# Layer 0 of a two-layer cross-attention and expert kernel: smaller loads, a folded router and moved casts

## The chip, the cores and the metric

The program runs on all 8 cores of one Trainium2 chip. Each core computes 128 of the 1024 tokens, with all 6404 context rows and all weights of its own; the cores don't talk to each other. The metric is the device time in microseconds of the slowest core. Before the change it is 391.93 us, the median of 3 runs (391.52 to 392.47).

## What is computed

Two layers, each a cross attention and a block of experts, each on a layer norm of x and added to x. Layer 0's "attention" is linear in the mean of the context:

```python
# layer 0, cross attention: x1 = layernorm(x), x2 = context (6404 x 128)
part1 = einsum('bld,ed->ble', x1, W[:, :128])
part2 = einsum('bld,ed->be', x2, W[:, 128:]) / x2.shape[1]      # the mean of the context
x = x + part1 + part2[:, None, :] + b
# layer 0, experts: 8 of them, 128 -> 512 -> 128; xn = layernorm(x)
wg_n = wg / max(norm(wg, axis=1), 1e-4)
logits = (xn @ w_red) @ wg_n.T                                  # w_red 128 x 16, wg 8 x 16
gates = softmax(logits); idx = argmax(gates)
h = gelu(einsum('td,edf->etf', xn, w1) + b1)
x = x + (h @ w2 + b2)[idx] * gates[idx]
# layer 1: attention with 16 heads of 64 over the 6404 context rows, then a shared and 8 routed GEGLU experts
```

## The kernel before, in words

Four blocks run one after the other: the constants (with the first loads on SyncE's queue), `layer0_block`, `attention_block` and `layer1_experts_block`. A block ends when every engine has ended its part, and only then does the next start. Within a block each engine has a list of instructions in a fixed order, and the engines wait for each other by semaphores; there is no planner. All loads are issued by SyncE in the order of `FirstLoads.start` and `FirstLoads.go_on` and are worked off in that order by the core's 16 DMA engines.

The context comes twice: transposed (`ctxT`, 128 features by 6528 keys, fp32, 3.34 MB) in 8 pieces, and by tiles of 128 keys (`ctx_tiles`) in 8 pieces. For each transposed piece ScalarE makes a fp16 high half (L319), GpSimd the fp16 rest (L311), and VectorE a sum over the keys (L406). When all pieces are summed, VectorE reduces the sums (L407) and spreads the mean to 128 equal rows (L408); TensorE multiplies them by the second half of W (L349) on top of the first half (L346). Between these it runs warming matmuls (`keep_warm`, L99), which compute nothing that is used. VectorE has added the bias in the meantime (L410) and prepared the router's norm (L412, L413); then it adds the linear result (L415) and the layer norm follows (L115 to L120, transposed by TensorE at L138, copied at L130).

The router has two matmuls in a row: the reduction by `w_red` (L357), a copy (L427), and the product with the normalized `wg` (L384). VectorE makes the gates of it (L429 to L437, L144 to L148). The experts: `up(e)` is four matmuls (L366), Gelu with bias b1 by ScalarE (L336), `down(e)` four matmuls (L377), added with the gate by VectorE (L446). The profile records each fp32 matmul as two. The gates are turned (L389) behind `down(0)` for the bias b2 (L394, L441). After the additions of experts 5 and 6 VectorE also casts two pieces of the tiled context to fp16 each (L451, `CTX_HIGH_AFTER`); GpSimd casts the other four in the attention block (L812), and makes the low halves of all eight (L818). At its end ScalarE loads the table for the next block (L339). The attention block starts on GpSimd with a clearing (L793) and the spread of the key biases (L797), which waits for the query loads, then a product with the value bias (L801); on VectorE with a layer norm. Its first score matmul is L588.

## Time and profile before

| | |
|---|---|
| Median of the runs | 391.93 us (391.52 to 392.47) |
| The profiled execution's own time | 391.24 us |
| Its span on the slowest core, core 7 | 389.4 us, from the first to the last instruction |
| Spans of the 8 cores | 383.5 to 389.4 us |
| Busy on core 7 | PE 355.4 us (91%), DVE 305.0, ACT 262.6, POOL 237.1 |
| Loaded | 21.09 MB, nearly all in the first 49 us and two later stretches |

PE is TensorE, PEld its weight loads, DVE VectorE, ACT ScalarE, POOL GpSimd, SP SyncE. The busy shares are those of the whole span, most of which is the attention of layer 1. Layer 0 ends at about 48 us, and there the shares say little: which wait ends last at each step is to be read from the timeline, instruction by instruction.

### The profile page before, as it was taken

How to read it: one execution, taken by the hardware profiler on the slowest of the kernel's cores; microseconds unless marked ns; L12 is line 12 of the kernel's file. 1: busy time of each engine (PE TensorE's matmuls, PEld its weight loads, DVE VectorE, ACT ScalarE, POOL GpSimd, SP SyncE). 2: the span in 40 equal slices, each digit the busy share in tenths (PEclk: the TensorE clock that was granted, in tenths of full speed). 3: DMA queues.
4: the chain of work that ended last, by engine and by line, in shares of the span. 5: the costliest groups of instructions: out<-in, count | busy, mean ns of one | idle time of the engine just before them, and what ended most of it. 6: DMA issues, size and time to landing. Idle time of an engine off the chain costs nothing. (4 is left out here: it accounts for less than half of the span.)

```text
span 389.4 us, 10429 instructions; the slowest of 8 cores (383.5 to 389.4 us)
## 1 busy us (share of the span) xinstructions
PE 355.4 (91%) x4462; PEld 328.7 (84%) x4462; DVE 305.0 (78%) x418; ACT 262.6 (67%) x351; POOL 237.1 (61%) x151
## 2 busy tenths in 40 slices
PE   0469999987999999999999999999999996798997
PEld 0459887766999999999999999999999995797897
DVE  4473447789899989988998899799889979694553
ACT  3336667767777867777787787777768876596221
POOL 2740099004766767877778788667767767775710
PEclk9977999999999999999999999999999999899999
DMA  7999700600000000000000000000000007500000
GB/s 174 271 325 319 279 5 0 244 0 3 2 2 2 2 3 2 2 2 3 2 2 2 2 2 3 2 3 2 3 2 2 0 3 244 243 2 3 3 2 7
DMA packets 6125, 21.09 MB, mean 54 GB/s; under 512 B 1464, under 2 KB 2112, under 8 KB 5696
## 3 DMA queue, kind: packets, MB, share of 16 engines
q1 hardware_dynamic: 6080, 20.43, 16.0%
q8 instruction: 35, 0.57, 0.6%
q14 instruction: 10, 0.08, 0.1%
HBM read 20.36 MB, written 0.07 MB: 52 GB/s over the span
## 5 line engine op out<-in xcount | busy, mean ns | idle before, releaser
L823 POOL TENSOR_TENSOR score_ring<-score_ring 128x1024 f16<-128x1024 f32 (+1 forms) x100 | 185.8, 1864 | 94.3 <-ACT score_ring L717 94.3
L613 PE MATMUL pv<-ctx_h,score_ring 128*128 128x129 f16 x816 | 144.9, 222 | 6.5 <-POOL score_ring L823 6.3
L615 PE MATMUL pv<-ctx_h,score_ring 128*128 128x129 f16 x816 | 145.0, 221 | 0.0
L614 PE MATMUL pv<-ctx_l,score_ring 128*128 128x128 f16 x816 | 144.9, 220 | 0.0
L907 DVE TENSOR_TENSOR score_ring<-score_ring,side 128x1024 f32<-128x1024 f32 (+1 forms) x104 | 123.1, 1191 | 3.8 <-PE side L629 3.8
L707 ACT ACTIVATE score_ring<-scores 128x1024 f32<-128x1024 f32 (+1 forms) x91 | 91.7, 1008 | 44.9 <-issue 28.4
L717 ACT ACTIVATE score_ring<-score_ring 128x1024 f32<-128x1024 f32 (+1 forms) x104 | 107.3, 1037 | 20.9 <-DVE score_ring L907 19.8
L588 PE MATMUL scores<-region 128*128 128x256 f16 x408 | 111.2, 273 | 2.4 <-DVE running_max L865 1.5
L865 DVE TENSOR_TENSOR running_max<-scores,running_max 128x1024 f32<-128x1024 f32 x77 | 94.1, 1221 | 22.3 <-ACT score_ring L707 21.5
L592 PE MATMUL scores<-region 128*128 128x256 f16 x408 | 111.2, 273 | 0.0
L589 PE MATMUL scores<-region 128*128 128x256 f16 x408 | 111.2, 273 | 0.0
L613 PEld LDWEIGHTS pv<-ctx_h,score_ring 128*128 128x128 bf16 x816 | 80.1, 98 | 9.5 <-ACT score_ring L717 4.7
L614 PEld LDWEIGHTS pv<-ctx_l,score_ring 128*128 128x128 bf16 x816 | 80.6, 99 | 0.9
L615 PEld LDWEIGHTS pv<-ctx_h,score_ring 128*128 128x128 f16 x816 | 80.1, 98 | 0.0
L588 PEld LDWEIGHTS scores<-region 128*128 128x128 f16 x408 | 40.5, 99 | 7.4 <-DVE running_max L865 2.4
L592 PEld LDWEIGHTS scores<-region 128*128 128x128 f16 x408 | 39.9, 98 | 4.6
L589 PEld LDWEIGHTS scores<-region 128*128 128x128 f16 x408 | 39.9, 98 | 3.5
L311 POOL TENSOR_TENSOR region<-score_ring,region 128x896 f16<-128x896 f32 (+4 forms) x8 | 13.6, 1733 | 8.8 <-ACT region L319 8.8
L854 DVE TENSOR_TENSOR running_max<-scores,running_max 128x512 f32<-128x512 f32 x22 | 15.0, 692 | 4.1 <-ACT score_ring L699 4.1
L699 ACT ACTIVATE score_ring<-scores 128x512 f32<-128x512 f32 (+1 forms) x26 | 15.2, 590 | 3.0 <-PE scores L592 2.2
L1066 ACT ACTIVATE score_ring<-up_ps 128x512 f32<-128x512 f32 x9 | 5.4, 598 | 15.1 <-PE up_ps L1038 15.1
L793 POOL MEMSET bk_pairs<- 128x16 f32 x1 | 0.1, 112 | 24.3 <-POOLq L278 24.3
(180 smaller groups left out, 381.4 us busy)
## 6 DMA issues: line engine op xcount, KB each, us to landing
ctx_raw<-in_up SPq DMA_DIRECT2D x1, 2304.0 KB, 9.9
region<-in_gate SPq DMA_DIRECT2D x1, 2304.0 KB, 10.3
region<-in_down SPq DMA_DIRECT2D x1, 2304.0 KB, 15.0
score_ring<-in_up SPq DMA_DIRECT2D x4, 512.0 KB, 12.0
score_ring<-in_down SPq DMA_DIRECT2D x4, 512.0 KB, 13.1
ctx_raw<-in_ctx_tiles SPq DMA_DIRECT2D x5, 384.0 KB, 17.5
score_ring<-in_ctxT SPq DMA_DIRECT2D x3, 448.0 KB, 7.6
ctx_raw<-in_ctx_tiles SPq DMA_DIRECT2D x3, 448.0 KB, 12.4
```

The source lines that it names most:

```text
L588: nc.tensor.matmul(out, ops.ctxT_h[:, keys], ops.q_h[:, q], start=True, stop=False)
L589: nc.tensor.matmul(out, ops.ctxT_l[:, keys], ops.q_h[:, q], start=False, stop=False)
L592: last = nc.tensor.matmul(out, ops.ctxT_h[:, keys], ops.q_l[:, q], start=False, stop=True)
L613: nc.tensor.matmul(out, high(t)[:, p], ops.ctx_h[:, tile, 0:AUG], start=begin, stop=False, skip_group_check=True)
L614: nc.tensor.matmul(out[:, 0:D], high(t)[:, p], ops.ctx_l[:, tile, :], start=False, stop=False, skip_group_check=True)
L615: last = nc.tensor.matmul(out, low(t)[:, p], ops.ctx_h[:, tile, 0:AUG], start=False, stop=end, skip_group_check=True)
L699: nc.scalar.activation(slot(t)[:, i * BANK:i * BANK + w], bank(u)[:, 0:w], ACT.Copy).then_inc(evacuated, 1)
L707: nc.scalar.activation(slot(t)[:, 0:w], score_ps[t % 2][:, 0:w], ACT.Copy).then_inc(evacuated, units_of(s))
L717: nc.scalar.activation(slot(t)[:, 0:w], slot(t)[:, 0:w], ACT.Exp, scale=EXP_SCALE).then_inc(exp_done, 1)
L823: nc.gpsimd.tensor_tensor(low(t)[:, 0:w], slot(t)[:, 0:w], high(t)[:, 0:w], ALU.subtract).then_inc(rest_done, 1)
L865: nc.vector.tensor_tensor(running, scores, running, ALU.max).then_inc(max_done, units_of(s))
L907: nc.vector.tensor_tensor(by_tile, by_tile, spread(g).unsqueeze(1).to_broadcast([P, n, ROWS]), ALU.subtract).then_inc(shift_done, 1)
```

## The change

- `context_piece` cuts at whole tiles: 7, 7, 7, 7, 7, 6, 5 and 5 tiles (896 to 640 keys) in place of per cents of the keys.
- The two halves of W come in one load, ahead of the second piece. The bias is one row of 128 numbers and is added by a matmul with a row of ones; it was copied to 128 rows and added by VectorE. `w_red` comes transposed, 16 rows. Between pieces only the bias, `wg` and `w_redT` are loaded, behind piece 1; b1 and b2 come behind the whole context.
- The router's two matrices are multiplied into one 128 x 8 matrix while the context arrives: VectorE's small steps stand between its sums, ScalarE's root behind piece 4, TensorE's transpose and product behind the first linear matmul. After the layer norm a single matmul gives the logits, and VectorE reads them from PSUM without a copy.
- ScalarE makes the mean rows, by a scaled copy of a constant 1/6404 which GpSimd sets.
- The 50 warming matmuls ahead of the mean become two times 14, each behind the landing of piece 5 and 6; the 8 ahead of the second router matmul go.
- GpSimd makes the rests of pieces 0 to 3 at once and those of 4 to 7 only when the normalized x is transposed (`LOW_EARLY`). Then it casts tile pieces 0 and 1, in layer 0; the other six it casts in the attention block. VectorE casts none.
- The gates are turned behind `up(2)` and b2 is multiplied behind `up(3)`; VectorE adds b2 behind expert 1.

The diff, cut to its core:

```diff
 def context_piece(i):
-    cuts = [0, 14, 28, 42, 56, 70, 82, 92, 100]
-    stop = PADDED if i == PIECES - 1 else KEYS * cuts[i + 1] // 100
-    return slice(KEYS * cuts[i] // 100, stop)
+    cuts = [0, 7, 14, 21, 28, 35, 41, 46, KT]
+    return slice(P * cuts[i], P * cuts[i + 1])
...
     def start(self, sp):
         sp.dma_start(self.x[:], self.src["x"]).then_inc(self.x_loaded, 16)
         self.context_piece(sp, 0)
+        sp.dma_start(self.w12T, self.src["w12T"]).then_inc(self.l0_loaded, 16)
...
-        small = [(self.w1T, src["w1T"], self.l0_loaded), (self.w2T, src["w2T"], self.l0_loaded),
-                 (self.bias, src["b"].to_broadcast([P, D]), self.l0_loaded),
-                 (self.w_red[:], src["w_red"], self.r_loaded), (self.wg[:], src["wg0"], self.r_loaded),
-                 (self.b1[:], src["b1"], self.r_loaded), (self.b2[:], src["b2"], self.r_loaded)]
         for i in range(1, PIECES):
             self.context_piece(sp, i)
-            for dst, s, done in small[i - 1:i]:
-                sp.dma_start(dst, s).then_inc(done, 16)
+            if i == 1:
+                sp.dma_start(self.bias, src["b"]).then_inc(self.l0_loaded, 16)
+                sp.dma_start(self.wg[:], src["wg0"]).then_inc(self.r_loaded, 16)
+                sp.dma_start(self.w_redT, src["w_redT"]).then_inc(self.r_loaded, 16)
+        for dst, s, done in [(self.b1[:], src["b1"], self.b_loaded),
+                             (self.b2[:], src["b2"], self.b_loaded)]:
+            sp.dma_start(dst, s).then_inc(done, 16)
...
-CTX_HIGH_AFTER = {5: [0, 1], 6: [2, 3]}
-CTX_HIGH_LATER = range(4, PIECES)
+CTX_HIGH_EARLY = range(0, 2)
+CTX_HIGH_LATER = range(2, PIECES)
+
+LOW_EARLY = 4
...
+            nc.gpsimd.memset(first.per_key, 1.0 / KEYS).then_inc(per_key_set, 1)
             for i in range(PIECES):
+                if i == LOW_EARLY:
+                    pool.wait_ge(ln1.ready, 1)
                 pool.wait_ge(ctxT_high, i + 1)
                 nc.gpsimd.tensor_tensor(ops.ctxT_l[:, context_piece(i)], ctxT[:, context_piece(i)],
                                         ops.ctxT_h[:, context_piece(i)], ALU.subtract)
+            for i in CTX_HIGH_EARLY:
+                pool.wait_ge(first.ctx_loaded[i], 16)
+                nc.gpsimd.tensor_copy(ops.ctx_h[:, tile_piece(i), 0:D], first.ctx[:, tile_piece(i), :]).then_inc(first.ctx_high, 1)
...
-            act.wait_ge(squared, 1)
-            nc.scalar.activation(norm[:], norm[:], ACT.Sqrt).then_inc(norm_rooted, 1)
+                if i == 4:
+                    act.wait_ge(squared, 1)
+                    nc.scalar.activation(norm[:], norm[:], ACT.Sqrt).then_inc(norm_rooted, 1)
+            act.wait_ge(per_key_set, 1)
+            act.wait_ge(summed, 1)
+            nc.scalar.activation(mean_rows[:], first.per_key, ACT.Copy, scale=mean[:]).then_inc(mean_ready, 1)
             ln1.scalar(act)
...
             nc.tensor.matmul(linear_ps[:, 0:D], xT0[:], first.w1T, start=True, stop=False)
-            keep_warm(nc, b2_ps, ones16, 50)
+            nc.tensor.matmul(linear_ps[:, 0:D], ones[0:1, :], first.bias, start=False, stop=False)
+            pe.wait_ge(wgn_ready, 1)
+            nc.tensor.transpose(b2_ps[0:GATE_DIM, 256:256 + E], wgn[:], ident[0:E, 0:E]).then_inc(wgn_turned, 1)
+            pe.wait_ge(wgnT_ready, 1)
+            nc.tensor.matmul(router_ps[:, 0:E], first.w_redT, wgnT[:], start=True, stop=True).then_inc(router_done, 1)
+            for i in (PIECES - 3, PIECES - 2):
+                pe.wait_ge(ctxT_loaded[i], 16)
+                keep_warm(nc, up_ps[0], ones16, 14)
             pe.wait_ge(mean_ready, 1)
...
-            nc.tensor.matmul(router_ps[0:GATE_DIM, 128:128 + TOK], w_red[:], xT1[:], start=True, stop=True).then_inc(red_done, 1)
+            nc.tensor.matmul(router_ps[:, 256:256 + E], xT1[:], router[:], start=True, stop=True).then_inc(logits_done, 1)
...
-            keep_warm(nc, up_ps[0], ones16, 8)
-            pe.wait_ge(redT_ready, 1)
-            pe.wait_ge(wgnT_ready, 1)
-            nc.tensor.matmul(router_ps[:, 256:256 + E], redT[:], wgnT[:], start=True, stop=True).then_inc(logits_done, 1)
             up(0)
             up(1)
             down(0)
-            pe.wait_ge(gates_ready, 1)
-            nc.tensor.transpose(b2_ps[0:E, 0:TOK], hot[:], ident[:]).then_inc(gates_turned, 1)
             for e in range(2, E):
                 up(e)
                 if e == 2:
+                    pe.wait_ge(gates_ready, 1)
+                    nc.tensor.transpose(b2_ps[0:E, 0:TOK], hot[:], ident[:]).then_inc(gates_turned, 1)
+                if e == 3:
+                    pe.wait_ge(first.b_loaded, 32)
                     pe.wait_ge(gatesT_ready, 1)
                     nc.tensor.matmul(b2_ps[:, 128:128 + D], gatesT[:], b2[:], start=True, stop=True).then_inc(b2_done, 1)
...
-            link(nc.vector.reduce_sum(mean[:], sums[:], AX))
-            nc.vector.tensor_scalar(mean_rows[:], ones[:], mean[:], 1.0 / KEYS, ALU.mult, ALU.mult).then_inc(mean_ready, 1)
-            dve.wait_ge(first.l0_loaded, 48)
-            link(nc.vector.tensor_tensor(x[:], x[:], first.bias, ALU.add))
-            dve.wait_ge(first.r_loaded, 64)
-            link(nc.vector.tensor_tensor(sq[:], wg[:], wg[:], ALU.mult))
-            nc.vector.reduce_sum(norm[:], sq[:], AX).then_inc(squared, 1)
+                if i == 3:
+                    dve.wait_ge(first.r_loaded, 32)
+                    link(nc.vector.tensor_tensor(sq[:], wg[:], wg[:], ALU.mult))
+                    nc.vector.reduce_sum(norm[:], sq[:], AX).then_inc(squared, 1)
+                if i == 4:
+                    dve.wait_ge(norm_rooted, 1)
+                    link(nc.vector.tensor_scalar(norm[:], norm[:], 1e-4, None, ALU.max))
+                    link(nc.vector.reciprocal(norm[:], norm[:]))
+                    nc.vector.tensor_scalar(wgn[:], wg[:], norm[:], None, ALU.mult).then_inc(wgn_ready, 1)
+                if i == 5:
+                    dve.wait_ge(wgn_turned, 1)
+                    nc.vector.tensor_copy(wgnT[:], b2_ps[0:GATE_DIM, 256:256 + E]).then_inc(wgnT_ready, 1)
+                if i == 6:
+                    dve.wait_ge(router_done, 1)
+                    nc.vector.tensor_copy(router[:], router_ps[:, 0:E]).then_inc(router_ready, 1)
+            nc.vector.reduce_sum(mean[:], sums[:], AX).then_inc(summed, 1)
...
-                if e in CTX_HIGH_AFTER:
-                    for i in CTX_HIGH_AFTER[e]:
-                        dve.wait_ge(first.ctx_loaded[i], 16)
-                        nc.vector.tensor_copy(ops.ctx_h[:, tile_piece(i), 0:D], first.ctx[:, tile_piece(i), :]).then_inc(first.ctx_high, 1)
```

## Rows read from the trace of the kernel before

**Rows 1.** The cores' spans and their mean granted TensorE clock.

```profile
core 6: 383.5 us, clock 0.991
core 7: 389.4 us, clock 0.982
```

**Rows 2.** Timeline, core 7, context: start us, us, engine, line, operation, [idle before it].

```profile
8.55 1.09 DVE L406 TENSOR_REDUCE ctx_sums<-score_ring 128x1 f32<-128x897 f32 x1 [0.51 <-DMA score_ring<-in_ctxT]
...
14.85 0.76 PE L346 MATMUL linear_ps<-score_ring,region 128*128 128x128 f32 x2 [9.84 <-DMA score_ring<-in_b]
...
15.40 5.29 PE L99 MATMUL b_ps<-ones 128*128 128x128 bf16 x50
...
16.69 1.08 DVE L406 TENSOR_REDUCE ctx_sums<-score_ring 128x1 f32<-128x896 f32 x1 [3.11 <-DMA score_ring<-in_ctxT]
...
17.65 6.31 POOL L311 TENSOR_TENSOR region<-score_ring,region 128x896 f16<-128x896 f32 x4 [2.25 <-ACT region L319]
...
20.05 1.55 DVE L406 TENSOR_REDUCE ctx_sums<-score_ring 128x1 f32<-128x640 f32 x2 [0.34 <-DMA score_ring<-in_ctxT]
...
21.63 0.16 DVE L407 TENSOR_REDUCE ctx_mean<-ctx_sums 128x1 f32<-128x8 f32 x1
...
22.61 1.50 DVE L410 TENSOR_TENSOR x<-x,score_ring 128x128 f32<-128x128 f32 x1
...
22.75 0.49 PE L349 MATMUL linear_ps<-score_ring,region 128*128 128x128 f32 x2 [2.06 <-DVE region L408]
...
24.43 0.27 DVE L415 TENSOR_TENSOR x<-x,linear_ps 128x128 f32<-128x128 f32 x1
```

**Rows 3.** Timeline of core 7, from the router to the attention block's start.

```profile
26.81 0.29 DVE L130 COPY region<-turn_ps 128x128 f32<-128x128 f32 x1
...
29.37 3.78 PE L366 MATMUL up_ps<-region,score_ring 128*128 128x128 f32 x16
...
44.86 1.95 PE L377 MATMUL down_ps<-score_ring,running_max 128*128 128x128 f32 x16
...
47.58 0.20 ACT L339 ACTIVATE table_warmer<-ones 128x1 f32<-128x1 f32 x1
47.68 0.34 DVE L446 SCALAR_TENSOR_TENSOR x<-down_ps,hot,x 128x128 f32<-128x128 f32 x1
48.31 0.11 POOL L793 MEMSET bk_pairs<- 128x16 f32 x1 [24.34 <-POOLq L278]
```

**Rows 4.** Timeline of core 7, in the attention block.

```profile
49.51 1.71 DVE L120 TENSOR_SCALAR scaled<-x,ln_mv,ln_rstd 128x128 f32<-128x128 f32 x1
...
55.88 0.27 PE L588 MATMUL scores<-region 128*128 128x256 f16 x1
...
87.25 0.69 ACT L724 ACTIVATE diagonal<-ident,row_shift 128x128 bf16<-128x128 f32 x2
...
92.47 1.90 POOL L823 TENSOR_TENSOR score_ring<-score_ring 128x1024 f16<-128x1024 f32 x1 [24.65 <-ACT score_ring L717]
```

**Rows 5.** Timeline of core 6, at the attention block's start.

```profile
44.40 0.18 POOL L797 COPY bk_pairs<-bk 64x8 f32<-64x8 f32 x1 [0.88 <-DMA bk<-in_bk]
...
44.62 0.35 DVE L120 TENSOR_SCALAR scaled<-x,ln_mv,ln_rstd 128x128 f32<-128x128 f32 x1
...
50.00 0.27 PE L588 MATMUL scores<-region 128*128 128x256 f16 x1
```

**Rows 6.** DMA view of core 7, from 15 to 16 us.

```profile
DMA packets 188, 0.31 MB, mean 309 GB/s; under 512 B 83, under 2 KB 83, under 8 KB 188
```

**Rows 7.** Busy by stretch, core 7; behind POOL: granted clock, DMA share, GB/s.

```profile
25.00:30.00 5.00, 3.75 (x23) 2.79 (x23) 2.47 (x14) 1.49 (x2) 0.00 (x0) 0.50 1.02 317
```

**Rows 8.** Timeline of core 3, the experts' first and last matmuls.

```profile
29.00 2.05 PE L366 MATMUL up_ps<-region,score_ring 128*128 128x128 f32 x16
...
43.45 1.95 PE L377 MATMUL down_ps<-score_ring,running_max 128*128 128x128 f32 x16
```

**Rows 9.** Chain of waits of core 7, in layer 1's router: start us, us, what.

```profile
368.39 0.97 DVE value L146
```

More of the change, by code:

```diff
@@ L143, in one_hot_first_max @@
     bc = lambda ap: ap.to_broadcast([P, E])
-    link(nc.vector.reduce_max(peak[:], logits[:], AX))
-    link(nc.vector.tensor_tensor(hot[:], logits[:], bc(peak[:]), ALU.is_equal))
+    link(nc.vector.reduce_max(peak[:], logits, AX))
+    link(nc.vector.tensor_tensor(hot[:], logits, bc(peak[:]), ALU.is_equal))
     link(nc.vector.tensor_tensor(value[:], hot[:], rank[:], ALU.mult))
@@ L286, in layer0_block @@
         sq, norm, wgn, wgnT = sb("wg_sq", [E, GATE_DIM]), sb("wg_norm", [E, 1]), sb("wgn", [E, GATE_DIM]), sb("wgnT", [GATE_DIM, E])
-        redT, logits, top, ex, score = spare(3)[0:GATE_DIM, :], sb("logits0", [P, E]), sb("top0", [P, 1]), sb("ex0", [P, E]), sb("score0", [P, 1])
+        router, top, ex, score = sb("router0", [P, E]), sb("top0", [P, 1]), sb("ex0", [P, E]), sb("score0", [P, 1])
         peak, value, hot, gatesT = sb("peak0", [P, 1]), sb("value0", [P, E]), sb("hot0", [P, E]), spare(4)[0:E, :]
@@ L327, in _ @@
             nc.scalar.activation(ops.table_warmer[:], ones[:, 0:1], ACT.Gelu)
-            act.wait_ge(first.r_loaded, 64)
+            act.wait_ge(first.b_loaded, 32)
             for e in range(E):
@@ L430, in _ @@
-            link(nc.vector.reduce_max(top[:], logits[:], AX))
-            nc.vector.tensor_scalar(ex[:], logits[:], top[:], None, ALU.subtract).then_inc(shifted, 1)
+            logits = router_ps[:, 256:256 + E]
+            link(nc.vector.reduce_max(top[:], logits, AX))
+            nc.vector.tensor_scalar(ex[:], logits, top[:], None, ALU.subtract).then_inc(shifted, 1)
             one_hot_first_max(nc, link, logits, rank8, peak, value, hot)
@@ L1096, in _ @@
             link(nc.vector.tensor_copy(logits[:], router_ps[:, 0:E]))
-            one_hot_first_max(nc, link, logits, rank8, peak, value, gates[:, 1:E1])
+            one_hot_first_max(nc, link, logits[:], rank8, peak, value, gates[:, 1:E1])
             for e in range(1, E1):
```

48 lines of the change are left out of this document (22 added, 26 removed).

## The prediction

> **What bounds the kernel now.** I read the spans of the cores first, then the timeline of the first 60 us, then the packets in the same stretch, because all edits lie in layer 0 and its loads. The spans run from 383.5 to 389.4 us and the slowest core sets the time [rows 1]. The page calls TensorE 91% busy, but that is an average over the kernel; the edits are decided in the first 48 us. There the reader should see one chain on core 7: the last two pieces of the transposed context are summed from 20.05, the mean is reduced at 21.63, the linear matmul starts at 22.75 [rows 2], the experts' first matmul at 29.37, their last ends at 46.81, and the attention block starts at 48.31 [rows 3]. The first score matmul comes 55.88 - 48.31 = 7.57 us after that on core 7 [rows 3, 4]. On core 6 the block starts at 44.40 - 0.88 - 0.11 = 43.41 and the first score matmul comes 6.59 us later [rows 5]. What lies behind it takes the same time on both: 389.4 - 55.88 = 333.5 and 383.5 - 50.00 = 333.5 us [rows 1, 4, 5]. So a microsecond taken from layer 0 on the slowest core is a microsecond of the time, until another core is the slowest.
>
> **The change part by part,** for core 7, gains positive.
>
> *Loads and context sums: 2.7 us, from -0.3 to 4.1.* The second piece is summed at 8.55, 0.51 of idling and 1.09 of the first sum after that one began, so pieces follow each other by 1.6 us in this clean stretch [rows 2]. But the fifth is summed only at 16.69, after 3.11 us of waiting for it, and within that wait, at 14.85, the bias lands: a load of 128 copied rows, queued ahead of the fifth piece [rows 2]. The change makes that load one row and moves b1 and b2 behind the context; only the bias row, wg and 16 rows of w_redT are left between pieces. 448 KB in 1.6 us are 287 GB/s. Behind the first piece remain 2.88 MB of context and 0.13 MB of joint linear weights: 3.01 MB at that rate, 10.5 us after 6.95, let the last piece land at 17.4. SyncE is no limit: it queues all pieces long before they land, and has fewer issues ahead of them now. VectorE becomes late, however: between its sums it gets seven small instructions for the folded router, some 0.16 us each as the mean's reduction [rows 2], 1.1 us, while a sum takes 1.09 of the 1.6 us. I let it finish 1.5 us behind the last landing (today 21.63 - 20.8, some 0.8), so the mean's reduction starts at 18.9 in place of 21.63. Upper end: data are no limit but VectorE is, eight sums (7.7 us), 1.1 us of small work and 1.7 us of waits behind 6.95, so 17.5. Lower end: the gap isn't the bias's doing. For that speaks that from 15 to 16 us 83 packets under 512 bytes went by at 309 GB/s [rows 6]; then only 0.09 MB are saved, 0.3 us, against 0.6 us of added work. I take the middle: the gap lies where the bias lands.
>
> *Mean rows: -0.2 us, from -0.8 to 0.5.* From the mean's reduction to the linear matmul are 1.12 us [rows 2]. Now ScalarE makes the rows; its nearest row is the scaled copy of the same size, 0.69/2 = 0.35 us [rows 4]. With 0.16 for the reduction and 0.1 for two signals: 0.6, a gain of 0.5. But TensorE has 28 warming matmuls to run behind the folded router and ahead of this one. At 5.29/50 = 0.106 us each [rows 2] they take 3.0 us, and the folded router can't be done before about 17.2, so TensorE is free at 20.2 and not at 19.5: 0.7 us back.
>
> *Bias off VectorE: 1.1 us, from 1.0 to 1.2.* The linear matmul starts at 22.75 and its result is added only at 24.43, as the bias addition (1.50 us) and the router's squares stand ahead in VectorE's queue [rows 2]. Without them it is 0.49 for the matmul and 0.06, so 0.55 in place of 1.68. The bias becomes a matmul with a single row, in TensorE's long wait for the context, and costs nothing there; without that cover some 0.3 us.
>
> *First layer norm: -0.2 us, from -0.5 to 0.* Unchanged, but the 22 warming matmuls behind the linear one, 2.3 us at 0.106, were hidden by VectorE's late addition. Its x is normalized some 1.9 us after the addition starts (26.81 less 24.43 and the transpose's half us [rows 2, 3]), so they can now stick out.
>
> *Router: 1.8 us, from 1.6 to 1.9.* From the end of the copy of the turned x at 27.10 to the experts' first matmul at 29.37 are 2.27 us: a matmul, eight warming ones, a copy, a matmul [rows 3]. One small fp32 matmul is left; the linear one took 0.49 [rows 2], and I take 0.45. ScalarE's exponent and Gelu table hang on the logits and move with them.
>
> *Experts: 0.3 us, from -1.2 to 1.0.* From the first to the last matmul it takes 46.81 - 29.37 = 17.44 us on core 7, where the granted clock was 0.50 of full, the 1.2 GHz level, from 25 to 30 us; on core 3 sixteen of them take 2.05 in place of 3.78 us, and the whole 45.40 - 29.00 = 16.40 [rows 3, 7, 8]. In the changed kernel TensorE is busy from about 17.2 on without the 2.06 us that core 7 idles ahead of the linear matmul [rows 2], so the 2.4 GHz level is likelier; I take half of the 1.0. Against it stands GpSimd. Its subtractions of pieces 4 to 7 now start when the turned x is ready, 6.3 us of them [rows 2], just when VectorE makes the gates. Under GpSimd's subtractions in layer 1 the multiplication at L146, eight columns wide, takes 0.97 us [rows 9]; I count its free length as 0.17, that of other small rows. Waiting at each of three GpSimd instructions of 1.9, 1.6 and 1.4 us, VectorE has the gates 5.2 us after the turned x. TensorE, whose turn of the gates was moved behind the third up, wants them at about 5.0: I charge 0.2, and some 1.2 where the waits fall worse. The Trainium skill's page "SBUF — State Buffer", section "Who interferes with whom", says that a VectorE instruction with two SBUF inputs, or in a two-port mode, and a GpSimd instruction that reads SBUF block each other for the whole instruction. By that rule, the trace agrees with the 0.97, each of the three waits can be as long as a subtraction.
>
> *Casts off VectorE: 0.25 us, from 0 to 0.3.* VectorE's last addition starts at 47.68, behind two casts, though the last matmul ended at 46.81. That looks like 0.8 us. But ScalarE, which loads its table for the next block, is done only at 47.78; with the 0.29 us from VectorE's end to the next block's start that is 48.07 and not 48.31 [rows 3]. The two pieces that GpSimd casts early come after its subtractions, about 29, and before the block's end near 42; on core 7 the casts today wait for no DMA. Where a core's DMA lags, up to 1 us of the block's end hangs on them. GpSimd casts two pieces more in the attention block, less than its 1.9 us subtraction each. Before its first work of the softmax it idles 24.65 us [rows 4], and that covers them; without it they cost 1.7 us.
>
> *Loads behind.* They all move up by the 3 us of the context, the block's start by 5.7. On core 6 GpSimd waits 0.88 us for the query biases, on core 7 not; there its product with the value bias runs beside VectorE's layer norm, which takes 1.71 and not 0.35 us [rows 4, 5]. That is the 7.57 against 6.59. I leave it at today's price; up to 1.0 us more is in it.
>
> **The sum:** 2.7 - 0.2 + 1.1 - 0.2 + 1.8 + 0.3 + 0.25 = 5.75, say 5.7 us. The profiled execution took 391.24 us with a span of 389.4; 391.24 - 5.7 = 385.5. It lies 0.7 below the median of the runs, 391.93, so I forecast 386.2.
>
> **The rivals.** (1) The gap ahead of the fifth piece is skew between DMA engines and not the bias. For it: 83 small packets in a microsecond cost no rate [rows 6]. Against it: where it lies. The first term is then -0.3, the sum 2.7, the time 389.2. (2) GpSimd's locks fall worse, once 1.0 us in the context sums and once 1.2 us on the gates: 388.4. (3) All goes well: the sums end at 17.5 (+1.4), the clock stays up (+0.5), the attention's lock goes (+1.0), 2.9 us more, 383.3; with one of these absent 384 or so. (4) Slower: the granted clock stays at 1.2 GHz in the experts. Place: layer 0's 64 fp32 matmuls, recorded as 128. Price: (3.78 - 2.05)/16 = 0.108 us each [rows 3, 8], 12.1 us on the 112 that ran fast, so 398.3. It decides from 53 of them on. For it: TensorE idles from 5 to about 15 and has 28 warming matmuls in place of 50 ahead of the mean. Against it: core 7 was at the lower level in its first experts and still ran all in 17.44 us [rows 3, 7]. (5) The change doesn't do what it says in one point: VectorE's casts are not what holds the block's end. That is in the sum.
>
> **How the numbers follow.** The forecast 0.59, rival 1 0.12, rival 2 0.12, rival 3 0.13, rival 4 0.03, and 0.01 for an end near today's. The range from 383.9 to 388.9 holds the forecast with its bounds, rival 2 and most of rival 3; it leaves out most of rival 1 and rival 4. A measurement of this kernel can tell about 0.2%, 0.8 us. Faster by more than that: all but rival 4 and the worst of rival 1, 0.93; within it 0.03; slower 0.04.
>
> **What would show it.** In the timeline of the changed kernel's slowest core: the mean's reduction at 18.9 (rival 1: 21.9), the linear matmul 1.3 us after it with TensorE's warming matmuls right ahead, the addition 0.55 after that, the experts' first matmul 0.45 after the turned x, their length 16.4 to 17.4 us, the next block 1.26 us behind their last, and the first score matmul 6.6 or 7.6 us after that. The prediction is wrong if the context's last piece lands no earlier, if the experts run long at 1.2 GHz, or if what lies behind the first score matmul is no longer 333 us.

## The result, and the profile after

| | median | against the kernel before |
|---|---|---|
| before | 391.52 us (11 runs beside the others) | |
| after | 388.27 us (386.58 to 390.69, 11 runs) | ratio 0.9906, 95% interval 0.9889 to 0.9924 |

The change makes the kernel faster by 0.9%, 3.3 us by the medians and 3.7 by the ratio. The forecast was a gain of 5.7 us, to 386.2 us. Runs in which one die was disturbed are left out of this and of every ratio and median below. The profiled execution of the changed kernel took 390.69 us, the longest of its eleven.

The cores' spans after, to be set beside [rows 1]:

```profile
core 2: 388.8 us, clock 0.982
...
core 6: 380.6 us, clock 1.000
core 7: 384.2 us, clock 0.995
```

In this execution core 7 gained 5.2 us, nearly what was forecast for it. But the slowest core is now core 2, at 388.8 us. That belongs to this execution: in the eleven of the changed kernel the slowest core is 2, 1, 7, 2, 4, 1, 4, 3, 2, 0 or 7, and 7, at 384.8 to 388.8 us. So two things have to be read: whether layer 0 gave what it should, and what makes core 2 slow. First the timeline of core 2 after, layer 0 (start us, us, engine, line, operation, [idle before it]), the counterpart of [rows 2, 3]:

```profile
17.83 3.17 PE L98 MATMUL up_ps<-ones 128*128 128x128 bf16 x28
...
18.81 0.16 DVE L442 TENSOR_REDUCE ctx_mean<-ctx_sums 128x1 f32<-128x8 f32 x1
19.07 0.40 ACT L338 ACTIVATE region<-score_ring,ctx_mean 128x128 f32<-128x128 f32 x1 [1.50 <-DVE ctx_mean L442]
20.79 0.74 PE L372 MATMUL linear_ps<-score_ring,region 128*128 128x128 f32 x2
...
21.57 0.29 DVE L444 TENSOR_TENSOR x<-x,linear_ps 128x128 f32<-128x128 f32 x1 [2.60 <-PE linear_ps L372]
...
23.83 0.29 DVE L129 COPY region<-turn_ps 128x128 f32<-128x128 f32 x1 [0.42 <-PE turn_ps L137]
...
24.48 2.03 PE L388 MATMUL up_ps<-region,score_ring 128*128 128x128 f32 x16
...
38.80 1.95 PE L399 MATMUL down_ps<-score_ring,running_max 128*128 128x128 f32 x16
...
41.51 0.83 POOL L324 CAST ctx_h<-ctx_raw 128x768 f16<-128x768 f32 x1 [0.45 <-DMA ctx_raw<-in_ctx_tiles]
42.65 0.11 POOL L811 MEMSET bk_pairs<- 128x16 f32 x1 [0.31 <-POOLq L283]
```

The mean is reduced at 18.81 (21.63 on core 7 before), the experts start at 24.48 (29.37) and end at 40.75 (46.81). The attention block starts at 42.65 (48.31). So layer 0 gave 5.7 us from slowest core to slowest core. The next lines are the same core in the attention block, the counterpart of [rows 4, 5]:

```profile
43.86 0.35 DVE L119 TENSOR_SCALAR scaled<-x,ln_mv,ln_rstd 128x128 f32<-128x128 f32 x1
...
47.47 0.49 PE L575 MATMUL pv<-xT,wqT 128*128 128x128 f32 x2 [1.64 <-DMA bk<-in_bk]
47.56 0.19 POOL L815 COPY bk_pairs<-bk 64x8 f32<-64x8 f32 x1 [4.80 <-DMA bk<-in_bk]
...
48.08 1.90 POOL L819 TENSOR_TENSOR score_ring<-ones,bv 128x1024 f32<-128x1024 f32 x1
...
50.03 3.78 PE L590 MATMUL side<-score_ring 128*128 128x128 f32 x16 [0.47 <-POOL score_ring L819]
...
53.60 0.42 PE L606 MATMUL scores<-region 128*128 128x256 f16 x1
```

The layer norm is not locked any more (0.35 us), and the turned x is ready at 45.3. Then TensorE waits until 47.5 for the query biases and weights, and GpSimd has waited for the biases since 42.8, 4.80 us. Only then can GpSimd make its product (L819), only then TensorE its 16 value-bias matmuls (L590), and these take 3.78 us. The view by stretches of core 2 shows the clock beside them; behind the engines stand granted clock, DMA share and GB/s:

```profile
46.00:48.00 2.00, 0.53 (x4) 0.41 (x5) 0.00 (x0) 0.00 (x0) 0.38 (x2) 1.00 0.54 211
48.00:50.00 2.00, 1.56 (x18) 1.36 (x18) 0.00 (x0) 1.51 (x4) 1.92 (x4) 0.73 0.20 73
50.00:52.00 2.00, 1.97 (x9) 1.97 (x10) 0.49 (x2) 1.70 (x3) 1.86 (x5) 0.50 0.04 16
52.00:54.00 2.00, 2.00 (x11) 1.85 (x11) 0.15 (x1) 0.00 (x0) 2.00 (x4) 0.50 0.01 4
54.00:56.00 2.00, 2.00 (x13) 1.45 (x11) 0.31 (x2) 0.60 (x1) 2.00 (x3) 0.56 0.00 0
56.00:58.00 2.00, 1.93 (x20) 1.54 (x17) 1.72 (x3) 1.75 (x4) 2.00 (x2) 1.00 0.00 0
```

Behind the idle stretch the clock is granted at 0.50, the 1.2 GHz level, until about 56 us. The first score matmul comes 53.60 - 42.65 = 10.95 us behind the block's start, where it was 7.58 at most. TensorE fell to that level on cores 0, 1, 2 and 4 and not on the other four, and the length of its wait for these loads alone doesn't separate them: 0.73 us on core 0, which fell, and 1.38 on core 7, which didn't. What lies behind the first score matmul takes 388.8 - 53.60 = 335.2 us on core 2, 2.9 more than on most cores. About 1.2 of that lie in the 2.4 us up to 56 (an estimate: half of the time at the lower level), and the rest probably in a later stretch from 320 to 350 us, where the granted clock is 0.94, 0.84 and 0.88. Such a later stretch is also in the kernel before (core 7, 0.83 from 330 to 340 us), so the change needn't be its cause. Over the eight cores the distance from the block's start to the first score matmul is 7.8 to 10.95 us, on average 9.4; before it was 6.6 to 7.6, on average 7.0.

### The profile page after: what moved, and what is told of

Same layout as the page of the kernel before. It is cut to its first block and busy times, and to the rows that moved or that the text cites. A ratio compares the mean times of both kernels' runs of the same rounds, so it can differ in the third digit from the quotient of the medians.

```text
span 388.8 us, 10374 instructions; the slowest of 8 cores (380.6 to 388.8 us)
## 1 busy us (share of the span) xinstructions
PE 354.4 (91%) x4434; PEld 327.9 (84%) x4434; DVE 301.7 (78%) x411; ACT 262.4 (67%) x352; POOL 240.8 (62%) x156
## 5 line engine op out<-in xcount | busy, mean ns | idle before, releaser
L320 POOL TENSOR_TENSOR region<-score_ring,region 128x896 f16<-128x896 f32 (+2 forms) x8 | 13.6, 1734 | 14.1 <-DVE region L129 8.0
L836 POOL TENSOR_TENSOR ctx_l<-ctx_raw,ctx_h 128x768 f16<-128x768 f32 (+1 forms) x8 | 13.1, 1680 | 0.0
```

## The experiments

"Mean of the cores" is the mean span of all eight cores over the runs of a kernel, less the same for the kernel before, run beside it: it doesn't depend on which core is the slowest, and shows small effects better than the median. Each median is of 4 (e4, e5) to 11 (after, e12) executions. Where the text reads a trace, it is that of one execution of the kernel, and the arrival of loads differs between executions.

| run | median us | ratio, 95% interval | mean of the cores |
|---|---|---|---|
| after | 388.27 | 0.9906 (0.9889, 0.9924) | some -4.5 (against the kernel before as run beside e1 to e10) |
| e1 | 384.36 | 0.9813 (0.9781, 0.9844) | -5.8 |
| e2 | 391.16 | 1.0000 (0.9977, 1.0022) | +0.5 |
| e3 | 388.48 | 0.9932 (0.9907, 0.9957) | -3.0 |
| e4 | 385.39 | 0.9844 (0.9806, 0.9881) | -5.2 |
| e5 | 383.74 | 0.9815 (0.9772, 0.9858) | -6.6 |
| e6 | 383.60 | 0.9797 (0.9767, 0.9826) | -7.6 |
| e7, one execution | 388.77 | | -1.4 |
| e8 | 391.65 | 1.0001 (0.9985, 1.0017) | -0.2 |
| e9 | 390.67 | 0.9982 (0.9962, 1.0003) | -0.8 |
| e10, one execution | 384.96 | | -5.3 |
| e11 | 384.39 | 0.9794 (0.9761, 0.9828) | -7.9 |
| e12 | 392.84 | 0.9993 (0.9961, 1.0026) | -0.7 |

The kernel before had medians from 391.2 to 391.9 beside these kernels, and 392.6 beside e11 and e12.

### e1 and e2: the place of the query loads

e1 is the changed kernel with the query loads ahead of all tiled pieces, and with no casts in layer 0; e2 has them behind the last tiled piece, and the two early casts as in the changed kernel:

```diff
 # e1
-            if i == 4:
+            if i == 0:
                 self.aw.load_queries(sp)
...
-CTX_HIGH_EARLY = range(0, 2)
-CTX_HIGH_LATER = range(2, PIECES)
+CTX_HIGH_EARLY = range(0, 0)
+CTX_HIGH_LATER = range(0, PIECES)
 # e2
         for i in range(PIECES):
-            if i == 4:
-                self.aw.load_queries(sp)
             sp.dma_start(self.ctx[:, tile_piece(i), :], ctx_tiles[:, tile_piece(i), :]).then_inc(self.ctx_loaded[i], 16)
+        self.aw.load_queries(sp)
```

> The changed kernel with the query weights (wqT, wk, bq, bk) loaded ahead of all eight tiled context pieces instead of behind the fourth, and with no tiled piece cast in layer 0, so that GpSimd casts all eight in the attention block. Theory A (the loads are bound by throughput and did not move up; the attention block now starts before its query weights are there, and that took back some 3 us): 1.6 MB less stand ahead of the query weights, at 300 GB/s 5.4 us, so they land near 42 and no engine waits long for them; the layer 0 block isn't held by a GpSimd cast; the first score matmul comes 6.6 to 7.6 us after the block's start instead of 7.8 to 11; the slowest core falls from 388.8 to about 385 us and the median from 388.3 to 384.5 to 385.5. Theory B (the score matmuls are late for another cause, such as the lower clock or GpSimd's order): the wait for bk goes but the first score matmul stays 8 to 11 us behind the block's start, and the time stays within 1 us of 388.3.

> The changed kernel with the query weights loaded behind all eight tiled pieces, 1.7 MB later. Theory A (the wait for these loads is on the path): they land near 49 to 50 instead of 47, the first score matmul moves by 2 to 3 us, more where TensorE's clock falls in the wait, and the median goes to 390.5 to 392. Theory B (something else holds the scores): within 1 us of 388.3.

Timeline of core 2 in e1, the attention block:

```profile
40.76 0.11 POOL L811 MEMSET bk_pairs<- 128x16 f32 x1 [11.56 <-POOLq L283]
...
40.94 0.19 POOL L815 COPY bk_pairs<-bk 64x8 f32<-64x8 f32 x1
...
41.45 1.90 POOL L819 TENSOR_TENSOR score_ring<-ones,bv 128x1024 f32<-128x1024 f32 x1
41.97 1.72 DVE L119 TENSOR_SCALAR scaled<-x,ln_mv,ln_rstd 128x128 f32<-128x128 f32 x1
...
46.47 2.03 PE L590 MATMUL side<-score_ring 128*128 128x128 f32 x16
...
48.34 0.27 PE L606 MATMUL scores<-region 128*128 128x256 f16 x1
```

No wait for the loads is left but on core 0, where GpSimd waits 3.03 us, and the value-bias matmuls take 2.03 to 2.05 us on all cores again. The first score matmul comes 7.5 to 7.6 us behind the block's start, the price that the prediction had left for it, and the time is 384.4. So the changed kernel loses 3.9 us of the median, more than it gains, to the order of its loads and to the early casts together; by the mean of the cores it is some 1.3. e1 changes both and doesn't separate them. In the traces the casts' share is small: on cores 2 and 4 the block's end came 1.90 and 2.11 us behind the last matmul in place of 1.22, on the other six not later. e2, which moves the loads alone, confirms the order from the other side, here on core 5:

```profile
49.99 0.18 POOL L814 COPY bk_pairs<-bk 64x8 f32<-64x8 f32 x1 [8.03 <-DMA bk<-in_bk]
...
53.07 3.76 PE L589 MATMUL side<-score_ring 128*128 128x128 f32 x16
```

With a layer 0 as short as that of the changed kernel (the attention block starts at 41.0 to 42.6 us) its time is that of the kernel before, within 0.2%: the first score matmul comes 11.8 to 14.8 us behind the block's start.

### e9: the same order in the kernel before

```diff
 # kernel before
-            if i == CTX_HIGH_LATER[0]:
+            if i == 0:
                 self.aw.load_queries(sp)
-CTX_HIGH_AFTER = {5: [0, 1], 6: [2, 3]}
-CTX_HIGH_LATER = range(4, PIECES)
+CTX_HIGH_AFTER = {}
+CTX_HIGH_LATER = range(0, PIECES)
```

> The kernel before the change, with the query loads ahead of all tiled context pieces and none of the context's tiled casts in layer 0. Theory A (the query loads hold up the block only where it starts as early as after the change; before it the block started at 48.3 us on the slowest core, and the query weights were there at 48.5 at the latest): the first score matmul comes 6.6 to 7.6 us behind the block's start as before, layer 0 gains at most the 0.25 us of VectorE's casts, and the time is 391.2 us, within 0.5. Rival B (the load order would have paid in the kernel before as well, so that it has nothing to do with the change): 388.5 us or less.

Measured 390.67, ratio 0.9982 (0.9962 to 1.0003): 0.7 us by the ratio and 1.5 at most, so theory A. e12 below has the same casts and the old order of loads, and its mean of the cores is -0.7 for -0.8 here: in the kernel before the order is worth nothing that was measured. It became worth something by the change, not by itself. A surprise is in it: the distance from block start to first score matmul is 7.57 on all eight cores, where the kernel before has 6.6 on four of them and 6.8 on one. Early biases let GpSimd's product run beside VectorE's layer norm. Late ones keep them apart, as core 0 of e12 shows, where the distance is 6.58:

```profile
47.07 0.35 DVE L120 TENSOR_SCALAR scaled<-x,ln_mv,ln_rstd 128x128 f32<-128x128 f32 x1
47.45 0.18 POOL L797 COPY bk_pairs<-bk 64x8 f32<-64x8 f32 x1 [1.47 <-DMA bk<-in_bk]
```

So a load that came somewhat late saved a microsecond on some cores of the kernel before; e6 takes that up.

### e3 and e8: what held up the context's pieces

e3 is the kernel before with the bias as one row, added by a matmul with a row of ones; e8 is the kernel before with only b1 and b2 behind the context.

```diff
 # e3
-self.w1T, self.w2T, self.bias = in_ring(D), in_ring(D), in_ring(D)
+self.w1T, self.w2T, self.bias = in_ring(D), in_ring(D), in_ring(D)[0:1, :]
-         (self.bias, src["b"].to_broadcast([P, D]), self.l0_loaded),
+         (self.bias, src["b"], self.l0_loaded),
+nc.tensor.matmul(linear_ps[:, 0:D], ones[0:1, :], first.bias, start=False, stop=False)
-dve.wait_ge(first.l0_loaded, 48)
-link(nc.vector.tensor_tensor(x[:], x[:], first.bias, ALU.add))
```

> The kernel before with one edit: the bias is loaded as one row and added by a matmul with a row of ones, the load of 128 copied rows and VectorE's bias addition are gone; the other small loads stay between the context's pieces. Theory of the prediction (the copied rows make the gap ahead of the fifth piece): the fifth piece is summed at about 14.5 instead of 16.4 to 17.6 on the cores with a gap, the mean is reduced 2 us earlier, VectorE adds the linear result 1.1 us sooner, in all 3 us on the slowest core, 388.5 to 389.5. Rival (the gap comes from skew between the DMA engines or from traffic of the other cores, not from this load): the gap stays in some cores, the mean's reduction stays within 0.5 us, only the addition is sooner, 390.3 to 391.

> The kernel before the change, with only the loads of b1 and b2 moved behind the last transposed context piece, under a semaphore of their own; the bias is still copied to 128 rows. Theory A (of the small loads it is the copied bias row that holds up the pieces, as e3 gave 2.8 us with that alone): the mean's reduction starts at up to 21.5 to 21.9 us on the slowest core as before, and the time is 391.2 us, at most 0.5 us below the kernel before. Rival B (each small load between the pieces costs about alike, so that two of six give a third of what all give): the mean's reduction starts 0.8 to 1.0 us earlier and the time is 390.3 us.

e3 alone gives 2.7 us. That holds two things: the pieces come sooner, and VectorE no longer adds the bias. The mean's reduction starts at 17.7 to 19.0 us over the cores (17.8 to 21.9 before), 2.0 earlier on average, and the linear result is added 1.37 us behind its matmul in place of 1.68 or 2.77. The wait of some 3 us ahead of the fifth piece was there on five of eight cores before (0, 2, 3, 4 and 7: 2.98 to 3.75 us; 0.25 to 0.30 on the others), and on none in e3 (0.75 at most). The bias has landed at 10.21 (core 5 of e3, where TensorE waits for it) and not at 14.85 [rows 2]:

```profile
10.21 0.77 PE L346 MATMUL linear_ps<-score_ring,region 128*128 128x128 f32 x2 [5.62 <-DMA score_ring<-in_b]
```

e8 doesn't change the time. Core 4 of e8 has the gap at the same place as core 7 of the kernel before, the bias landing at 14.88:

```profile
16.61 3.65 DVE L409 TENSOR_REDUCE ctx_sums<-score_ring 128x1 f32<-128x896 f32 x4 [3.13 <-DMA score_ring<-in_ctxT]
```

So the gap goes with the copied row. That b1 and b2 cost nothing at all isn't shown: in e8's trace the gap is on four cores (2.33 us on core 7, 3.03 to 3.20 on 0, 3 and 4), the mean's reduction starts at 20.6 us at the latest and not at the 21.5 to 21.9 expected, 0.8 earlier on average than before, as its rival had it; only the time shows none of that. What inside the copying load takes the time, and why only some cores have the gap, wasn't tried.

### e4 and e5: fewer warming matmuls

```diff
 for i in (PIECES - 3, PIECES - 2):
     pe.wait_ge(ctxT_loaded[i], 16)
-    keep_warm(nc, up_ps[0], ones16, 14)
+    keep_warm(nc, up_ps[0], ones16, 4)
```

e4 is this in the changed kernel, e5 in e1.

> The changed kernel with 4 + 4 warming matmuls instead of 14 + 14 between the folded router and the mean's matmul. If these matmuls delay it, as the prediction has it, it starts 0.6 us after the mean's reduction instead of 1.9 to 2.0, and layer 0 is 1.3 us shorter as long as the clock stays up. Rival: without them TensorE's clock is at its lower level in the experts, sixteen matmuls take 3.8 instead of 2.0 us, and the gain is taken back or turned into a loss of up to 1 us. The median then is 387 by the first and 388.3 to 389.3 by the second, but part of a gain is lost again while the query weights land at 47.

> The kernel of e1 (query loads ahead of all tiled context pieces, no casts in layer 0), and 4 + 4 instead of 14 + 14 warming matmuls ahead of the linear step's second half. Theory A (the two gains add up): in e4 the linear matmul started 0.71 us behind the mean's reduction instead of 1.98, and the layer norm gave 0.28 of it back, so 0.9 to 1.0 us are left; e1 took 384.4 us, so 383.3 to 383.6 us here, with the first score matmul 7.5 us behind the start of the attention block on every core. Rival B (e4 gained only because its loads met the block in another way, and the layer norm's path is held by something else): 384.4 us, as e1. Rival C (TensorE falls to its lower clock in the linear step or the experts, as fewer warmers run): the 16 up matmuls take 2.0 us a group more on some cores, and the time is 386 us or more.

Timeline of core 0 in e4; the linear matmul now waits for ScalarE's rows alone:

```profile
18.24 0.16 DVE L442 TENSOR_REDUCE ctx_mean<-ctx_sums 128x1 f32<-128x8 f32 x1
18.50 0.40 ACT L338 ACTIVATE region<-score_ring,ctx_mean 128x128 f32<-128x128 f32 x1 [1.18 <-DVE ctx_mean L442]
18.95 0.79 PE L372 MATMUL linear_ps<-score_ring,region 128*128 128x128 f32 x2 [0.67 <-ACT region L338]
```

0.71 us from the reduction to the matmul, as the prediction's sum without warmers gave (0.6), in place of 1.98 with them. The layer norm gives 0.28 of the 1.27 us back (its 22 warmers stick out more), and on five of the eight cores the step from the turned x to the experts gives another 0.2 (0.57 in place of 0.36 us). In e5 the mean of the cores moves by 0.9 against e1; the ratio (0.9815 after 0.9813) can't show it. Not all of that is the warmers': the expectation had the first score matmul 7.5 us behind the block's start on every core, but it is 6.59 on cores 0, 2 and 4, whose query biases came 0.80 to 1.73 us late and kept GpSimd's product off the layer norm; in the trace that is 0.36 on average. That e4 beats the changed kernel by 2.9 us in the median and not by 1 isn't explained by that: by the mean of the cores it is some 0.7. The rest is probably which core the late query loads hit, with only four executions of e4; that isn't shown. No core fell to the lower clock in the experts for want of warmers.

### e6: GpSimd's product out of the layer norm's way

e5 with one instruction moved from the attention block to the end of GpSimd's list in layer 0:

```diff
+            pool.wait_ge(first.aw.values_loaded, 48)
+            nc.gpsimd.tensor_tensor(first.value_bias.rearrange("p (n t) -> p n t", t=TOK),
+                                    ones[:].unsqueeze(1).to_broadcast([P, PAIRS, TOK]),
+                                    first.aw.bv[:].unsqueeze(2).to_broadcast([P, PAIRS, TOK]), ALU.mult).then_inc(first.bias_spread, 1)
```

> The kernel of e5, and GpSimd's product of ones and value bias (1.90 us in the trace after the change, one instruction) goes from the start of the attention block into the layer 0 block, behind GpSimd's last low half. Theory A (in the attention block the product holds up VectorE's first layer norm while both run): the first score matmul comes 6.6 instead of 7.58 us behind the start of the block on every core, layer 0 stays as in e5, and the time is 1.0 us less than that of e5, 382.3 to 382.7 us. Rival B (the distance of 7.58 us is set by the queries' path alone): still 7.5, time as e5. Rival C (GpSimd now ends later than TensorE in layer 0, as the product waits for the values' loads): the block starts later by 1 us or more, time 384 us or more.

The distance is 6.6 to 6.8 us on all cores, as expected, 0.5 less than in e5 on average, and the mean of the cores falls by 0.95 more. But the median hardly moves (383.60 after 383.74) and misses the 382.3 to 382.7 expected. In the traced execution core 2, the slowest, lost 2 us elsewhere. Its timeline, context sums:

```profile
14.35 1.89 DVE L434 TENSOR_TENSOR wg_sq<-wg 8x16 f32<-8x16 f32 x1
...
20.64 0.16 DVE L447 TENSOR_REDUCE ctx_mean<-ctx_sums 128x1 f32<-128x8 f32 x1
```

The router's square of 8 x 16 elements takes 1.89 us, as long as one of GpSimd's subtractions (1.88), which run beside it. The fourth piece had also come 1.07 us late there. The mean is reduced at 20.64 where the other cores have 17.6 to 18.6. e10 shows more of such locks.

### e10: GpSimd's subtractions not held back

```diff
-LOW_EARLY = 4
+LOW_EARLY = -1
```

in e1, so that GpSimd works on at once instead of waiting for the experts' x.

> The kernel of e1, but GpSimd makes all its low halves as the pieces land, as in the kernel before, instead of holding the last four back until the experts' layer norm is done. Theory A (GpSimd and VectorE lock each other out, 1.4 to 1.7 us a time, and holding back takes these locks off the context sums): the mean's reduction starts 1 us or more later than in e1 (17.3 to 18.9 us over the cores there), at 18.5 to 20.5 us, and everything behind it by as much, some 1.0 to 1.5 us in all; the gates of the router take about as long. Rival B (the sums are held by the landing of the last piece alone, 17.4 us on core 7 before the change): the mean's reduction stays within 0.3 us of e1 on each core and the time at 384.4 us. Rival C: the locks are spread so that the sums win but the gates lose, 383.5 to 385 us with the router's part 0.5 us or more longer or shorter.

Core 4 of e10, first in the sums, then in the gates:

```profile
13.13 1.89 DVE L429 TENSOR_TENSOR wg_sq<-wg 8x16 f32<-8x16 f32 x1
...
25.95 0.17 DVE L145 TENSOR_TENSOR value<-hot,rank 128x8 f32<-128x8 f32 x1
...
26.35 0.17 DVE L147 TENSOR_TENSOR hot<-value,peak 128x8 f32<-128x8 f32 x1
...
27.08 0.23 DVE L455 TENSOR_SCALAR hot<-hot,score 128x8 f32<-128x8 f32 x1
```

And the same gates in the changed kernel, core 2, where GpSimd's held-back subtractions run beside them:

```profile
25.40 0.71 DVE L145 TENSOR_TENSOR value<-hot,rank 128x8 f32<-128x8 f32 x1
...
26.34 1.37 DVE L147 TENSOR_TENSOR hot<-value,peak 128x8 f32<-128x8 f32 x1
...
28.13 0.94 DVE L455 TENSOR_SCALAR hot<-hot,score 128x8 f32<-128x8 f32 x1
```

Theory A is half right. The mean's reduction came at 17.65 to 19.81 us (17.34 to 18.92 in e1), later by about 0.9 on the slowest core and by 0.5 on average, not by 1 or more on all. The gates took 2.6 us from the turned x (24.67 to 27.31 on core 4) in place of 4.95. The gates of the changed kernel are ready at 29.07 and TensorE wants them at about 29.15, so the longer gates cost nothing there: holding the subtractions back moves the locks from a place where they count to one where they are just covered. The one execution's time, 384.96 us beside e1's 384.36, is too little to price that. The sums keep their 1.06 to 1.09 us beside GpSimd's subtractions, and the square goes from 0.16 (alone, in e11) to 1.89. The Trainium skill's page "SBUF — State Buffer", section "Who interferes with whom", says that a VectorE reduction never contends with GpSimd on this chip, while an operation with two SBUF inputs does, with a GpSimd instruction that reads SBUF. The traces agree, by the numbers just given.

### e11: the router's small steps earlier

e6, with the steps of the folded router on VectorE and ScalarE behind the sums of pieces 0 to 3 in place of 3 to 6 (ScalarE's root from behind the high half of piece 4 to that of piece 1):

```diff
-                if i == 3:
+                if i == 0:
                     dve.wait_ge(first.r_loaded, 32)
                     link(nc.vector.tensor_tensor(sq[:], wg[:], wg[:], ALU.mult))
...
-                if i == 4:
+                if i == 1:
                     dve.wait_ge(norm_rooted, 1)
...
-                if i == 5:
+                if i == 2:
                     dve.wait_ge(wgn_turned, 1)
...
-                if i == 6:
+                if i == 3:
                     dve.wait_ge(router_done, 1)
```

> The kernel of e6, with VectorE's and ScalarE's instructions for the folded router moved from behind the sums of pieces 3 to 6 to behind the sums of pieces 0 to 3. Theory A (behind piece 3 VectorE does not idle before the mean's reduction, so the router's seven small instructions, 1.6 us together, up to 3 us on a core where the first of them takes 1.89 instead of 0.6 us beside GpSimd, stand on the path; ahead of piece 4 VectorE idles 0.3 to 1.2 us a piece for the loads, which hides them): the mean's reduction starts 0.7 to 1.3 us earlier, at 16.6 to 17.8 us instead of 17.55 to 20.64, everything behind it too, and the time is 382.5 us or a little less. Rival B (the last piece lands just before its sum, so that nothing is won): the last sum now idles for a DMA, the mean's reduction moves by less than 0.3 us, time 383.6. Rival C (the weights of the router land late, so that sum 1 waits for them): idle time before the router's first instruction with a DMA as releaser, time 383.6 or more.

Core 4 of e11:

```profile
8.96 0.16 DVE L434 TENSOR_TENSOR wg_sq<-wg 8x16 f32<-8x16 f32 x1 [1.94 <-DMA score_ring<-in_w_redT]
...
13.54 3.64 DVE L431 TENSOR_REDUCE ctx_sums<-score_ring 128x1 f32<-128x896 f32 x4
17.21 0.16 DVE L447 TENSOR_REDUCE ctx_mean<-ctx_sums 128x1 f32<-128x8 f32 x1
```

Rival C, mostly. The router's weights land only near 9 us, VectorE waits 1.94 us for them with a finished piece behind the wait, and it is busy without a pause from there to the mean. The reduction comes at 17.2 to 18.3 us, some 0.3 earlier than in e6 apart from that kernel's core 2; the time is unchanged (0.9794 after 0.9797). The wait for both router loads stood in the wrong place: the square needs only wg.

### e7 and e12: the casts alone

The kernel before with the two lines of `CTX_HIGH_AFTER` and `CTX_HIGH_LATER` changed as in e9 but the load order kept; e12 is the same kernel, timed.

> The kernel before the change without VectorE's casts of the tiled context in layer 0 (all eight pieces are cast by GpSimd in the attention block); the load order is unchanged. Theory A (the casts end behind TensorE's last matmul and hold the block's end): the attention block starts 1.22 to 1.26 us behind the last down matmul on every core, where it was 1.50 on six cores, 2.0 on core 5 and 2.4 on core 3; the rest as before, 391 us. Rival B (the end is held by something else): 1.50 us stay. And by what e9 showed (no casts, query loads first: the first score matmul 7.57 us behind the block's start on all cores, where it was 6.59 on four before), the distance here tells whether the casts or the load order set it: 6.6 us on some cores with the order unchanged, or 7.57 on all.

> The same kernel as e7 (the kernel before without VectorE's casts of the tiled context in layer 0), now timed. e7's single look gave 388.8 us, below all of some forty runs of the kernel before. Theory A (the casts are worth what the start of the block shows, 0.28 us on most cores, up to 1.1 on a core whose cast ends last): 391.0 to 391.5 us, and e7 was a low draw. Rival B (the casts cost more than the prediction gave them, 0.25 us, as they also held the attention block's order): 389.3 us or less.

The block starts 1.22 us behind the last down matmul on every core in both, and the distance is 6.6 on some cores again: casts set the first, loads the second. The single execution at 388.8 us was a low draw; with eleven the ratio is 0.9993 (0.9961 to 1.0026), and the 0.28 us that the start of the block shows can't be seen in the time.

## Why the prediction was right and where it was wrong

The measured 388.27 us lies in the range, from 383.9 to 388.9, but that is in part luck: two errors of opposite sign met in it. Layer 0 gave more than was forecast, and the attention block took back more than that. The forecast was made for core 7, so I compare core 7 with core 7, before and after:

| step | forecast | measured | from |
|---|---|---|---|
| mean's reduction | 2.7 | 3.2 | 21.63 to 18.44; slowest core 18.96 |
| mean rows | -0.2 | -0.9 | 1.12 us to 1.98 |
| bias off VectorE | 1.1 | 0.9 | 1.68 to 0.78 |
| first layer norm | -0.2 | 0.1 | 2.67 to 2.55 |
| router | 1.8 | 1.9 | 2.27 to 0.36 |
| experts | 0.3 | 1.2 | 17.44 to 16.27 |
| end of the block | 0.25 | 0.3 | 1.50 to 1.22 |
| layer 0 | 5.75 | 6.7 | 48.31 to 41.60 |
| to the first score matmul | 0 | -1.4 | 7.57 to 9.00; core 2: 10.95 |

**Loads and context sums.** Right in its cause, as e3 shows, and in its place: the mean's reduction came at 18.8 on core 2 for 18.9 forecast. That VectorE becomes the limit was right too: behind the fourth sum it doesn't idle, the router's seven small steps stand between the sums.

**Mean rows.** The working was right (0.6 without warmers, 0.71 in e4), the size not: the 28 warmers started at 17.83 and not at 17.2, and took 2.96 us, so TensorE was free later. 0.9 lies just outside the range given.

**Bias off VectorE, layer norm, router, end.** Right within 0.3. The linear matmul took 0.74 and not 0.49 us, which is the 0.2 missing in the bias's term.

**Experts.** Too careful. All eight cores ran them at the 2.4 GHz level in 16.27 us, and the gates, with locks of 0.71, 1.37 and 0.94 us, were ready 4.95 us after the turned x, for 5.2 forecast, and just in time. Rival 4, the clock at 1.2 GHz in the experts, did not occur on any core.

**The end on stray cores.** On cores 2 and 4 the block's end hung on GpSimd's early cast, 1.90 and 2.11 us behind the last matmul in place of 1.22, which the prediction had put at up to 1 us and left out of the sum.

**The step that failed** is "Loads behind": "They all move up by the 3 us of the context" and "I leave it at today's price". The query biases' landing can be read as the start of their issue and the time from there to landing. Core 7, before and after:

```profile
L466 SPq DMA_DIRECT2D bk<-in_bk x1: 2062/2062/2062, 30.1 to 30.1; - x1
DMA to landing us min/median/max: 15.3/15.3/15.3
...
L484 SPq DMA_DIRECT2D bk<-in_bk x1: 1663/1663/1663, 29.4 to 29.4; - x1
DMA to landing us min/median/max: 16.7/16.7/16.7
```

They landed at 45.4 us before and at 46.1 after, 0.7 later and not 3 earlier. Over the eight cores they moved up by 4.8 us at most and came 2.6 later at worst (core 4), 1.1 earlier on average, while the block's start moved up by 5.1 on average. The context did come sooner, and the loads behind it did not keep that. Core 7 by stretches, before and after (granted clock, DMA share and GB/s at the end):

```profile
5.00:15.00 10.00, 0.16 (x2) 0.18 (x2) 4.64 (x5) 3.82 (x4) 7.00 (x4) 1.00 0.96 246
15.00:40.00 25.00, 21.70 (x167) 20.01 (x168) 12.25 (x37) 11.40 (x27) 6.63 (x5) 0.80 0.99 320
...
5.00:15.00 10.00, 1.51 (x5) 1.00 (x4) 6.30 (x8) 5.09 (x7) 6.59 (x4) 1.00 0.97 299
15.00:40.00 25.00, 22.13 (x193) 21.22 (x194) 12.26 (x36) 14.72 (x42) 8.61 (x7) 1.00 0.99 293
```

The DMA engines were as busy in both kernels. Up to 15 us they moved more after the change, 299 for 246 GB/s, and from there to 40 us less, 293 for 320. Why they moved less isn't shown.

With loads 3 us earlier core 7 would not have waited, as its biases had lain ready 3 us before GpSimd took them at 48.5. On the five cores where GpSimd already waited before, 0.88 us on core 6 [rows 5] to 2.31 on core 5, the prediction's own 5.7 and 3 would have added 2.7 us of waiting; that conclusion it didn't draw. TensorE's fall to the 1.2 GHz level came on top, 3.78 - 2.03 = 1.75 us in L590 alone on core 2. In e1 the wait's cost and the fall are gone, and its 384.4 us lies 1.8 below the forecast; about 1.0 of that is layer 0's larger gain (6.7 for 5.75).

**The rivals.** The time of 388.3 is that of rival 2 (388.4), but not by its mechanism: no lock on the gates reached TensorE. Rival 1 is refuted by e3. Rival 3's attention lock did go on all eight cores (0.34 to 0.35 us), but only because GpSimd stood waiting. Behind the first score matmul remained 332.2 to 335.2 us (332.3 to 333.6 before), as forecast but for core 2.

**The best version** of these is e6 or e11, which can't be told apart: 2.0% below the kernel before (0.9797 and 0.9794), twice the gain of the change. By the ratio e1 (0.9813) can't be told from them either; by the mean of the cores they are 2 us better.

## What to carry to other kernels

When a stage is shortened, set the new start of the next stage beside the landing of each load that it opens with; a load that lands "just in time" before is a wait after, and the order of the transfers can then be worth as much as the edit. Don't take it for granted that loads move up with the ones ahead of them: read their landing. Put what the next stage needs first ahead of what it needs last. And when a change moves which core is the slowest, compare core with core, and the mean of the cores, before you judge a term of the sum.

## What the runs showed that was not expected

- A wait for a DMA can cost twice: on core 2 the granted clock went from 1.00 (46 to 48 us) to 0.50 (50 to 54 us) behind the wait for the query loads, and 16 small fp32 matmuls took 3.78 in place of 2.03 us. It fell on four of the eight cores, and there on none in e1, where TensorE doesn't wait for these loads.
- Behind the load that copies one row to 128, VectorE idled 3.13 us for the next piece (1.1 to 1.3 ahead of the others on that core, in e8); with one row in their place, added by a matmul, the kernel is 2.7 us faster (e3), while moving two ordinary small loads gained nothing in the time (e8).
- A load that came late saved a microsecond: GpSimd's product then missed VectorE's layer norm (0.35 in place of 1.72 us). With the product moved, all cores had the microsecond (e6), the norm's step taking 0.35 to 0.93 us.
